# Gate network in units of two heads with row and column tiles, and the square of the mixture one sequence earlier

### What does this kernel compute?

```python
stats = jnp.concatenate([_stats(f_short), _stats(f_long), _stats(delta), _stats(v)], -1)   # 16 per token and head
hidden_exp = jnp.broadcast_to(x[:, :, None, :], (B, L, H, D))
gate_in = jnp.concatenate([hidden_exp, stats], -1)
h1 = jax.nn.gelu(gate_in @ W1 + b1, approximate=False)        # W1: (128 + 16) x 128
logits = h1 @ W2 + b2 + base_bias                             # W2: 128 x 4
p = jax.nn.softmax(logits / temp[:, None], -1)
...                                                           # floor of 0.05 on two weights, normalised again
o = p[..., 0:1] * f_short + p[..., 1:2] * f_long + p[..., 2:3] * delta + p[..., 3:4] * v
o = o + 0.5 * jax.nn.sigmoid(conv_residual_logit)[None, None, :, None] * f_short
o = _rmsnorm(o, rms_w)                                        # over the 32 features of a head
return o.reshape(B, L, H * DV) @ Wo
```

### Which lines change?

The unit of the gate network is now two heads and one of four blocks of 512 tokens (`j`). The statistics product of a head uses only that head's 32 rows of weight and statistics, the two heads of a unit in different rows and different banks. The logits are computed with `w2` as the stationary operand and 512 hidden columns moving; the four heads of a block write to partitions 0, 32, 64 and 96 of one bank. ScalarE copies that bank to `logits_fm` (in the words of `sq`), and TensorE transposes it in four pieces, so that tokens lie on partitions again. There are four hidden buffers for two. ScalarE's square moves from the middle of the fifth sequence to the middle of the fourth, and its root from behind the fifth to behind the first piece of the fifth. One semaphore is new; another (`l1_scale_done`) is merged into `l1_abs_sums`.

```diff
-        ps_logits = ps[:, 7, 0:NG * H * 4].rearrange("p (g h k) -> p g h k", h=H, k=4)
+        logits_fm = sq[:].rearrange("p g d -> p (g d)").rearrange("p (j x) -> p j x", j=4)
+        ps_logits = flat(PB).rearrange("p (g h x) -> p g h x", h=H, x=DH)[:, :, :, 0:4]
...
# ScalarE
-            for u in range(2 * H):
+            def logits_to_sbuf(j):
+                act.wait_ge(gate_logits_in_ps, j + 1)
+                act.copy(logits_fm[:, j, :], PB[:, j, :]).then_inc(gate_logits_fm_done, 1)
+
+            for u in range(NB):
                 act.wait_ge(gate_sum_done, u + 1)
-                act.activation(h1[:, u % 2, :], h1[:, u % 2, :], ACT.Gelu, bias=b1[:]).then_inc(gate_hidden_done, 1)
+                act.activation(h1[:, u % 4, :], h1[:, u % 4, :], ACT.Gelu, bias=b1[:]).then_inc(gate_hidden_done, 1)
+                if u % 2 and u >= 5:
+                    logits_to_sbuf(u // 2 - 2)
+            logits_to_sbuf(2)
+            logits_to_sbuf(3)
...
-            for b in range(EARLY - 1):
+            for b in range(3):
                 period(hidden, b)
             for piece in range(2):
-                hidden(EARLY - 1, piece)
+                hidden(3, piece)
             act.wait_ge(mix_done, 1)
             act.activation(sq[:], mix_sl, ACT.Square).then_inc(mix_done, 1)
-            for piece in range(2, PIECES):
-                hidden(EARLY - 1, piece)
+            for b, piece in [(3, p) for p in range(2, PIECES)] + [(4, 0)]:
+                hidden(b, piece)
             act.wait_ge(rms_sums_done, 1)
             act.activation(gate_tmp[:, 0, :], gate_tmp[:, 0, :], ACT.Sqrt, scale=1.0 / DH, bias=small[:, 7, 0:1]).then_inc(rms_done, 1)
+            for piece in range(1, PIECES):
+                hidden(4, piece)
...
# VectorE
-            for u in range(2 * H):
+            for u in range(NB):
                 dve.wait_ge(gate_stats_in_ps, u + 1)
...
-                if u >= 2:
-                    dve.wait_ge(gate_logits_in_ps, u - 1)
-                dve.tensor_tensor(h1[:, u % 2, :], flat(PA[:, 2 * (u % 2):2 * (u % 2) + 2, :]),
-                                  xw[:, 1024 * (u % 2):1024 * (u % 2) + 1024], ALU.add).then_inc(gate_sum_done, 1)
-
-            dve.wait_ge(gate_logits_in_ps, 2 * H)
+                if u >= 4:
+                    dve.wait_ge(gate_logits_in_ps, u // 2 - 1)
+                j = u // 2
+                dve.tensor_tensor(h1[:, u % 4, :].rearrange("p (a x) -> p a x", a=2), PA[:, 2 * (u % 2):2 * (u % 2) + 2, :],
+                                  bc(xw[:, 512 * j:512 * j + 512], 1, 2), ALU.add).then_inc(gate_sum_done, 1)
+
+            dve.wait_ge(gate_logits_in_ps, 8)
...
# TensorE
-            def gate_logits(u):
-
-                h, half = u // 2, u % 2
-                pe.wait_ge(gate_hidden_done, u + 1)
-                for i in range(NG // 2):
-                    ins = pe.matmul(ps_logits[:, NG // 2 * half + i, h, :], h1[:, u % 2, P * i:P * i + P], w2[:],
+            def gate_logits(j):
+
+                pe.wait_ge(gate_hidden_done, 2 * j + 2)
+                for h in range(H):
+                    ins = pe.matmul(PB[DH * h:DH * h + 4, j, :], w2[:], h1[:, (2 * j + h // 2) % 4, 512 * (h % 2):512 * (h % 2) + 512],
                                     start=True, stop=True)
                 ins.then_inc(gate_logits_in_ps, 1)
 
-            for u in range(2 * H):
-                h, half = u // 2, u % 2
+            def logits_to_tokens(j):
+                pe.wait_ge(gate_logits_fm_done, j + 1)
+                for r in range(4):
+                    ins = pe.transpose(PB[:, j, P * r:P * r + P], logits_fm[:, j, P * r:P * r + P], ident[:])
+                ins.then_inc(gate_logits_in_ps, 1)
+
+            for u in range(NB):
                 if u >= 2:
-                    gate_logits(u - 2)
-                for k in range(2):
-                    j = 2 * half + k
-                    ins = pe.matmul(PA[:, 2 * (u % 2) + k, :], w1s[:, h, :], statsT[:, 512 * j:512 * j + 512],
-                                    start=True, stop=True)
+                    pe.wait_ge(gate_sum_done, u - 1)
+                j, pair = divmod(u, 2)
+                for a in range(2):
+                    h = 2 * pair + a
+                    hs = slice(DH * h, DH * h + DH)
+                    ins = pe.matmul(PA[:, 2 * (u % 2) + a, :], w1s[hs, h, :], statsT[hs, 512 * j:512 * j + 512], start=True, stop=True)
                 ins.then_inc(gate_stats_in_ps, 1)
-            gate_logits(2 * H - 2)
-            gate_logits(2 * H - 1)
+                if pair and j:
+                    gate_logits(j - 1)
+            gate_logits(3)
+            for j in range(4):
+                logits_to_tokens(j)
```

More of the change, by code:

```diff
@@ L318, in attention_mix_kernel @@
         x_again_in = sem("x_again_in")
+        gate_logits_fm_done = sem("gate_logits_fm_done")
         l1_ones_in = sem("l1_ones_in")
@@ L374, in attention_mix_kernel @@
         l1_abs_total = sem("l1_abs_total")
-        l1_scale_done = sem("l1_scale_done")
         l1_ternary_done = sem("l1_ternary_done")
@@ L987, in _ @@
                                pattern=[[1, C], [0, 2], [-1, C]], channel_multiplier=0).then_inc(G_is_identity, 1)
-            pool.wait_ge(l1_scale_done, 1)
+            pool.wait_ge(l1_abs_sums, 2)
             link(pool.tensor_scalar(wt[:], wt[:], w_scale[:, 2:3], None, ALU.mult))
@@ L1196, in _ @@
             link(dve.tensor_scalar(w_scale[:, 1:2], PB[:, 0, 0:1], 1.0 / (D * D), 1e-5, ALU.mult, ALU.max))
-            dve.reciprocal(w_scale[:, 2:3], w_scale[:, 1:2]).then_inc(l1_scale_done, 1)
+            dve.reciprocal(w_scale[:, 2:3], w_scale[:, 1:2]).then_inc(l1_abs_sums, 1)
             def token_stats(i):
@@ L1495, in _ @@
                     pe.wait_ge(proj_w_in, 64)
-                    pe.wait_ge(l1_scale_done, 1)
+                    pe.wait_ge(l1_abs_sums, 2)
                 if i:
```

### Where does the old version spend its time?

How to read it: one execution, slowest core, us unless ns; L and a number is a source line. 1 busy time by engine, 2 the same in 40 slices (tenths; PEclk the granted TensorE clock), 3 DMA queues, 4 the chain that set the end, 5 groups by cost and what they waited for, 6 DMA issues and landing times.

```text
span 501.8 us, 11845 instructions
## 1 busy us (share of the span) xinstructions
PE 398.5 (79%) x4965; PEld 298.3 (59%) x4965; DVE 301.1 (60%) x511; ACT 253.1 (50%) x386; POOL 168.0 (33%) x185
## 2 busy tenths in 40 slices
PE   1837576779647688789989958988779989999994
PEld 0423476769546577547678847876545655655542
DVE  5495199999481788923385441126667777777411
ACT  1455878675653700153454442421267665766771
POOL 3800447940711000620032673554444335201100
PEclk9979857999957555579989985999899999999997
DMA  7940000030030011020022421142221221221000
GB/s 215 219 88 1 4 1 2 11 75 1 0 108 5 3 40 51 3 85 1 0 85 84 139 88 55 31 124 50 50 52 44 55 59 49 58 60 35 14 12 11
DMA packets 41347, 25.96 MB, mean 52 GB/s; under 512 B 20532, under 2 KB 38477, under 8 KB 41165
## 3 DMA queue, kind: packets, MB, share of 16 engines
q1 hardware_dynamic: 40165, 24.73, 18.3%
q10 hardware_dynamic: 1128, 0.47, 0.4%
HBM read 16.53 MB, written 1.05 MB: 35 GB/s over the span
## 4 chain that ended last, share of the span: by engine, by line
PE 54%; DVE 16%; ACT 14%; POOL 6%; issue 5%; DMA 2%; SPq 2%; ACTq 0%; POOLq 0%; DVEq 0%
PE ps L566 5%; PE ps L539 5%; PE ps L1760 5%; PE ps L1743 5%; PE ps L554 3%; PE ps L1728 3%; PE ps L1609 3%; DVE arena L669 3%; PE ps L1718 2%; PE ps L1599 2%; PE ps L509 2%; DVE arena L1396 2%; POOL arena L999 2%; POOL arena L690 2%; PE ps L1657 2%
## 5 line engine op out<-in xcount | busy, mean ns | idle before, releaser
L669 DVE TENSOR_REDUCE arena<-ps 128x2 f32<-128x512 f32 x128 | 82.4, 684 | 25.5 <-PE ps L539 25.2
L610 ACT ACTIVATE arena<-ps 128x512 f32<-128x512 f32 x128 | 72.3, 599 | 29.8 <-PE ps L554 24.5
L539 PE MATMUL ps<-arena 96*128 96x256 bf16 x256 | 48.7, 277 | 6.9 <-DVE arena L669 6.4
L554 PE MATMUL ps<-arena 99*128 99x256 bf16 x256 | 47.6, 273 | 0.9 <-DMA arena<-arena 0.6
L1043 POOL TENSOR_SCALAR arena<-arena,gall 128x512 f32<-128x512 f32 x10 | 17.8, 1786 | 57.6 <-DMA arena<-in_experts 57.6
L539 PEld LDWEIGHTS ps<-arena 96*128 96x128 bf16 x256 | 19.4, 98 | 28.2 <-DVE arena L669 19.6
L566 PE MATMUL ps<-arena 128*9 128x256 f32 x512 | 33.7, 380 | 1.4 <-ACT arena L610 1.1
L1284 DVE TENSOR_TENSOR hT<-arena 128x62 f32<-128x62 f32 (+15 forms) x31 | 27.8, 896 | 1.1
L554 PEld LDWEIGHTS ps<-arena 99*128 99x128 bf16 x256 | 24.3, 98 | 6.9 <-ACT arena L610 2.8
L1286 DVE TENSOR_TENSOR arena<-arena,hT 128x62 f32<-128x62 f32 (+15 forms) x31 | 24.1, 777 | 1.1
L1743 PE MATMUL ps<-xnT,arena 128*128 128x256 f32 x80 | 22.7, 409 | 2.2 <-POOL arena L1043 1.5
(11 more groups left out here) (316 smaller groups left out, 942.2 us busy)
## 6 DMA issues: line engine op xcount, KB each, us to landing
arena<-arena SPq DMA_DIRECT2D x192, 32.0 KB
arena<-in_experts SPq DMA_DIRECT2D x10, 514.0 KB, 4.0
arena<-in_frev SPq DMA_DIRECT2D x16, 256.0 KB, 4.8
we<-in_experts SPq DMA_DIRECT2D x6, 514.0 KB, 3.9
X<-in_x SPq DMA_DIRECT2D x2, 512.0 KB, 5.1
arena<-arena SPq DMA_DIRECT2D x16, 64.0 KB, 2.0
y<-in_x SPq DMA_DIRECT2D x1, 1024.0 KB, 5.6
out_dram<-k_sl SPq DMA_DIRECT2D x8, 128.0 KB, 1.9
```

What stands on the lines that cost most here:

```text
L539: ins = pe.matmul(ps_first[:, u % 2, L * t:L * t + L], KT[0:PAD_ROWS, b % 3, h, P * t:P * t + P], QT[0:PAD_ROWS, b % 3, h, :], start=True, ...
L554: ins = pe.matmul(ps_scores[:, u % 3, L * t:L * t + L], KT[0:PAD_ROWS + MROWS, b % 3, h, P * t:P * t + P], QT[0:PAD_ROWS + MROWS, b % 3, h ...
L610: act.activation(E1[:, u % 8].rearrange("p t q -> p (t q)"), ps_scores[:, u % 3, :], ACT.Exp, scale=DS ** -0.5).then_inc(l1_exp_done, 1)
L669: dve.reduce_max(row_max[:, b % 2, :, h], ps_first[:, u % 2, :].rearrange("p (t k) -> p t k", t=2), axis=AX.X).then_inc(l1_max_done, 1)
```

### How long did it take before?

| what | value |
|---|---|
| time, median of 3 runs | 511.33 us (509.25 to 511.41) |
| the profiled execution: time, span | 503.56 us, 501.8 us |
| mean granted TensorE clock | 0.865 |
| busy TensorE / weight loads | 398.5 us (79%) / 298.3 us (59%) |
| busy VectorE / ScalarE / GpSimd | 301.1 us (60%) / 253.1 us (50%) / 168.0 us (33%) |
| the gate network, first statistics product to last logit | 221.44 to 252.39 us |
| experts of the first five sequences on TensorE | 252.89 to about 292 us |
| granted clock at 228 to 250 us, and at 300 to 306 us | 1.00, 0.50 |

### Did it help?

New time over old: 0.9615, so faster.

The changed kernel takes 490.0 us (median of 10 runs, 482.15 to 493.99); the kernel before took 511.37 us beside it (502.75 to 526.45, 10 runs). The ratio is 0.9615, with a 95% interval of 0.9455 to 0.9776. Ratios leave out, for each kernel, the executions that are over 1.5% longer than its fastest. The profiled execution took 487.58 us with a span of 485.8 us, 16.0 us under the span before; the medians differ by more, 21.4 us, as the profiled execution before was one of the shorter ones.

What follows compares the result with a forecast made beforehand. The prediction took TensorE to bound the gate network, and TensorE's wait for the normalised mixture to cost time behind the experts. 511.3 - 11 - 5.5 gave about 494 us, range 486 to 503, if TensorE also idles less behind.

Steps and rivals of the forecast that it cites:

- two units from 7.0 to 3.0 us: Gate network: statistics products run two at once and logits three at once, so TensorE needs about 3.0 us instead of 7.0.
- from 31 to about 18 us: Gate network: the whole stretch, 221.44 to 252.39 us before the change, was to shrink to about 18 us.
- a lower clock takes 2 us back: Gate network: a lower TensorE clock in the gaps may give back 2 us of the saving.
- 11 us are counted: Gate network: the saving entered in the forecast, after allowing for a lower clock in the gaps.
- 9.8 and some 3: Gate network: VectorE nearly sets the pace, with 9.8 us for eight adds and some 3 us of gaps.
- the step counted 1.5: Behind the gate network's adds: the new last copies and 16 transposes were to take about 1.5 us.
- TensorE's wait of 5.5 us: Behind the experts: TensorE idled from about 291.4 to 296.92 us for the normalised mixture; these 5.5 us were to go.
- the early square as the lever: Behind the experts: the square runs a period earlier, VectorE's sum had waited 7.58 us; root and table loads then fit.
- The square's 2 us: Fourth sequence: the moved square delays two Gelus by 2 us, which TensorE's work in hand should cover.
- The sum of 16.5 us: Whole kernel: the savings of 11 and 5.5 us, taken from 511.3 us to reach about 494 us.
- The way to be slower: Gate network: tiles do not overlap, 32 logits passes of 0.455 us at half clock, about 518 us; chance of slower 0.04.

### Why was the prediction right, and where its steps were off?

The prediction was 494 us, range 486 to 503; measured were 490.0, a ratio of 0.9615 (0.9455 to 0.9776). The main cause is that the gate network, a small network that weighs four streams in the first layer, was bound by TensorE and its products now run side by side: the stretch fell from 31.0 to 18.6 us, 12.4 of the 18.9 us gained up to the second layer. The rest is that TensorE no longer waits for the normalised mixture: the stretch behind the experts fell from 53.6 to 47.1 us.

**TensorE bounds the gate network, and side-by-side tiles, two for the statistics and four for the logits, bring two units from 7.0 to 3.0 us: right in the mechanism, but that 3.0 us came out is luck.** The trace has 1.92 us of statistics and 1.04 us of logits, but the 1.92 us is at a granted clock of 0.54. At full clock the statistics of two units took 1.15 us, 2.2 us with the logits: four row tiles ran side by side and not two, since the two units of a block lie in different groups of 32 rows.

Each tiling was taken away alone. With the statistics on all 128 rows again the eight passes of two units (two for each float32 product) took 3.70 us at full clock, 3.2 times as long, the gate network 21.8 us and the kernel 491.97 us. With the logits of all heads in the same columns they took 3.60 us instead of 1.04, the gate network 25.9 us and the kernel 496.2 us. The column tiles thus bring 7.3 us and the row tiles 3.3 us of the gate network, the row tiles' share after what the lower clock took in the changed kernel. These are shares of the stretch: the intervals of both ratios overlap that of the changed kernel. The Trainium skill, "TensorE: Matmul & The Clock Gate", section "Measured speedup vs the span model", gives 2.38 times for three column tiles. Here four gave 3.60 / 1.04 = 3.5 times, so the trace agrees in kind; no run here has three.

**The stretch shrinks from 31 to about 18 us, a lower clock takes 2 us back, 11 us are counted: right in kind, slightly small.** Measured were 18.55 us, 12.4 us saved, with the loss to the clock already in it: from 223.8 to 230.5 us TensorE was granted half its clock, after two waits of 2.0 and 1.3 us. One block's logits took 1.82 us there for 1.04, and one block's statistics 1.92 us for 1.15, 1.5 us together; with the rest of that time the 2 us were of the right size, an estimate from these rows. The pace is no longer TensorE's alone: VectorE's eight adds stood from 222.58 to 235.64 us, 13.1 us with 3.5 us of gaps, which is what the step counted (9.8 and some 3). The last Gelu, logits, copy and transposes behind them took 4.3 us, 1.1 more than the 3.2 us behind the adds before, where the step counted 1.5. The Trainium skill, "TensorEngine Tiling (Array Packing)", section "PSUM Bottleneck", says that tiling speeds TensorE but not the emptying of PSUM. The trace agrees: VectorE's add, which reads PSUM, took 1.22 us before and after.

**VectorE's sum waited 7.58 us for the square, and moving the square a period earlier removes TensorE's wait of 5.5 us: the wait went, by a reason that the step left half out.** The square of the mixture and the root behind it are ScalarE's, the sum between them VectorE's. The prediction noted that the root now fits under the fifth sequence, but gave the early square as the lever. With the square early and only the root left behind the fifth sequence, VectorE waited 8.78 us for the root instead, and TensorE waited 4.6 us again, in the one execution that there is. In the kernel before, both ended together: the sum at 292.35 us, ScalarE's last Gelu, ahead of the root, at 292.29. Two waits of one length lay over one another, and the change takes both. The size was 6.5 us rather than 5.5, with two errors of opposite sign: the wait itself was 4.6 us, as TensorE's last expert product ended at 292.3 us and not at about 291.4, and the step left out that the transposes take 1.91 us for 3.00 without the wait (granted clock 1.00 for 0.62) and the output product behind them 3.21 for 3.81 (0.70 for 0.50).

**The square's 2 us are covered by TensorE's work in hand: right.** From 246.6 to 281.6 us TensorE's timeline has no gap, though two of ScalarE's Gelus come 2 us late.

**The sum of 16.5 us: too small up to the second layer (18.9 us) and close at the end of the profiled spans (16.0 us).** That closeness is partly luck: the medians differ by 21.4 us, and by the ratio's interval the gain is anything from 11 to 28 us. TensorE's clock in the second layer differs from trace to trace. From the fourth sequence's bias add to the fifth's it was granted 0.71 after and 0.95 before, and 3.9 us went there (20.4 us for 16.6). With square and root put back the kernel took 490.7 us, ratio 0.9682 (0.9606 to 0.9758), and its span was 3.3 us longer, not the 7 of the stretch: the next 8 us had the full clock there and 0.58 with the whole change. With the move alone, on the kernel before, the ratio was 0.9817 (0.9734 to 0.9899). The two parts sum to 5.0% and the whole is 3.9%, within the intervals. On the kernel before, the move keeps 1.0 to 2.7% at the end; on the new gate network its effect on the end time is not clear of the noise.

**The way to be slower, tiles that do not overlap, at 518 us: the price was wrong.** With the logits of all heads in the same columns, and the statistics still tiled, the kernel took 496.2 us; the 3.3 us of the row tiles on top would make about 500, an estimate. A block's eight passes then cost 3.6 us, 2.6 more, and of the 10 us for four blocks 7.3 reached the gate network; nor did the clock stay low, as the step had it (0.50 from about 226.3 to 233.0 us, but 1.00 from 234.8 to 249.6).

### What carries over to other kernels?

Where small products bind an engine, put them in different rows or columns of the array, with the thin weight stationary and the long operand moving, and pay for the turned layout with a copy and a transpose if ScalarE has room: here 14.9 us of logits on TensorE became 5.0 us and 2.0 us of transposes, with 2.2 us of copies on ScalarE. Before two durations are compared, see at which granted clock each was taken: 1.92 and 1.15 us here are the same work. When an engine's list is reordered to end a wait, follow the chain to the next step on the same engine: of a square and a root, moving the first alone brought nothing. Read a stage's own length in the trace beside the end time, since the clock further on can hide or add a few microseconds.

### What did the runs show of the hardware?

The granted clock of the same work differed between traces. The old gate network, which two of the traced kernels share, ran at full clock in one (0.94 over the stretch, 31.0 us) and at half clock in the other (0.52 from 226 to 273 us, 51.2 us), with TensorE busy for 46.59 of those 47 us. In the second, the statistics of the first two units ran at full clock (3.70 us), TensorE then paused 0.78 us for ScalarE's first Gelu, and the clock fell at about 227.4 us. In the first they took 5.40 us, at 0.67, with no pause behind them; the clock rose at 226 us, before they ended, and was 1.00 from 228 to 250 us. With row tiles and the logits still taken as 4 moving columns per loaded tile, the clock stayed at 0.50 for 35 us, TensorE busy for 34.83 of 35.2 us; the mean clock of that kernel's ten executions was 0.831 to 0.847, against 0.854 to 0.868 with the whole change. In the changed kernel, whose logits move 512 columns per loaded tile, the clock was 0.50 from 223.8 to 230.5 us and 1.00 from 230.7 to 240 us. What decides when it rises is not shown. A busy TensorE in the profile is thus no sign of a full clock; the granted clock of the stretch has to be read beside it.

Row tiles overlapped across units too: eight passes of 512 columns, two for each of four groups of 32 rows, took 1.15 us at full clock, against 3.70 us for eight passes on all 128 rows.
